# Weights by type made for all edges at once and staged by ScalarE, the fourth one-hot by ScalarE, the clears inside the loop's block

### What is the reference?

```python
v_src = V[src] + rel_v[edge_type].reshape(-1, H, DH)
...
ex = jnp.exp(logits - seg_max[dst])
denom = jax.ops.segment_sum(ex, dst, num_segments=n)
attn = ex / denom[dst]
agg = jax.ops.segment_sum(v_src * attn[..., None], dst, num_segments=n).reshape(n, D)
out = agg @ Wo + bo
```

### What does the change do?

The weights by type `e` become one buffer for all 832 columns of edges, filled by two VectorE operations of 128x6656 before the loop. In each visit ScalarE copies the visit's 128x64 of it into a slot `here`, which the `zs` matmuls read; these now come ahead of the `sums` matmuls. VectorE builds three one-hots, and ScalarE the fourth, as Relu(1 - |iota - rel|), two visits ahead. The two clears are done by GpSimd at the head of its part of the loop's block, and its additions wait for them.

```diff
--- before.py
+++ after.py
@@ -2360,12 +2360,16 @@
     with n:
         v = n.sb("v", [P, R, K4, D])
         hot = n.sb("hot", [P, R, K4, P])
-        e = n.sb("e", [P, R, K4, 2, H])
+        e = n.sb("e", [P, NU * K4, 2, H])
+        here = n.sb("here", [P, R, K4, 2 * H])
+        away = n.sb("away", [P, R, P])
+        minus = n.sb("minus_rel", [P, VMAX])
         sums = [n.ps(f"sums{b}", [P, P]) for b in range(R)]
         zs = [n.ps(f"zs{b}", [2 * H, P]) for b in range(R)]
         out, out_z = n.sb("out", [P, R, P]), n.sb("out_z", [2 * H, R, P])
-        v_in, hot_in, e_in, ready, summed, sums_out, added = (n.sems(x, R) for x in (
-            "v_in", "hot_in", "e_in", "ready", "summed", "sums_out", "added"))
+        v_in, hot_in, ready, summed, sums_out, added, apart, last_hot, here_in = (n.sems(x, R) for x in (
+            "v_in", "hot_in", "ready", "summed", "sums_out", "added", "apart", "last_hot", "here_in"))
+        e_in, turned_about, cleared = n.sem("e_in"), n.sem("turned_about"), n.sem("cleared")
         marks = net.marks
         with nc.Block() as block:
             @block.sync
@@ -2382,22 +2386,27 @@
             @block.vector
             def _(eng):
                 def build(i, b):
-                    eng.wait_ge(summed[slot(b)], nth(i, b))
-                    build_hot(net, eng, i, b, hot).then_inc(hot_in[slot(b)], 1)
+                    s = slot(b)
+                    eng.wait_ge(summed[s], nth(i, b))
+                    for k in range(K4 - 1):
+                        place = net.rel[:, bass.ds(i * TV + b, 1), k:k + 1].rearrange("p v k -> p (v k)")
+                        made = eng.tensor_scalar(hot[:, s, k, :], net.iota[:, :], place, None, ALU.is_equal)
+                    made.then_inc(hot_in[s], 1)
 
                 def weigh(i, b, unit):
                     s = slot(b)
                     u4 = bass.ds(unit * K4, K4)
-                    eng.wait_ge(summed[s], nth(i, b))
-                    mark(eng, marks)
-                    eng.tensor_tensor(e[:, s, :, 1, :], ex[:, u4, :], bc(net.type_f[:, u4].unsqueeze(2), [P, K4, H]), ALU.mult).then_inc(e_in[s], 1)
                     eng.wait_ge(v_in[s], nth(i, b) * 16 + 16)
+                    mark(eng, marks)
                     eng.tensor_tensor(v[:, s].rearrange("p k (h c) -> p k h c", h=H),
                                       v[:, s].rearrange("p k (h c) -> p k h c", h=H),
                                       bc(ex[:, u4, :].unsqueeze(3), [P, K4, H, DH]), ALU.mult).then_inc(ready[s], 1)
-                    eng.wait_ge(e_in[s], nth(i, b) * 2 + 1)
-                    eng.tensor_tensor(e[:, s, :, 0, :], ex[:, u4, :], e[:, s, :, 1, :], ALU.subtract).then_inc(e_in[s], 1)
-
+
+                eng.tensor_scalar(minus[:, :], net.rel[:, :, K4 - 1], -1.0, None, ALU.mult).then_inc(turned_about, 1)
+                every = [P, NU * K4, H]
+                eng.tensor_tensor(e[:, :, 1, :], ex[:, :, :], bc(net.type_f[:, :].unsqueeze(2), every), ALU.mult).then_inc(e_in, 1)
+                eng.wait_ge(e_in, 1)
+                eng.tensor_tensor(e[:, :, 0, :], ex[:, :, :], e[:, :, 1, :], ALU.subtract).then_inc(e_in, 1)
                 for b in range(2):
                     build(0, b)
                 for i, final in rolling(eng, last_turn(net, eng)):
@@ -2420,6 +2429,9 @@
                         at = to[:, bass.ds(base, P)]
                         eng.tensor_tensor(at, at, of[:, s, :], ALU.add).then_inc(added[s], 1)
 
+                for a in (acc, acc_z):
+                    eng.memset(a[:, :], 0.0).then_inc(cleared, 1)
+                eng.wait_ge(cleared, 2)
                 for i in turns(eng, turn_count(net, eng)):
                     bases = look_up_bases(net, eng, i)
                     for b in range(TV):
@@ -2427,9 +2439,28 @@
 
             @block.scalar
             def _(eng):
-                for i in turns(eng, turn_count(net, eng)):
+                def build(i, b):
+                    s = slot(b)
+                    eng.wait_ge(summed[s], nth(i, b))
+                    mark(eng, marks)
+                    eng.activation(away[:, s, :], net.iota[:, :], ACT.Abs, bias=minus[:, bass.ds(i * TV + b, 1)]).then_inc(apart[s], 1)
+                    eng.wait_ge(apart[s], nth(i, b) + 1)
+                    mark(eng, marks)
+                    eng.activation(hot[:, s, K4 - 1, :], away[:, s, :], ACT.Relu, bias=1.0, scale=-1.0).then_inc(last_hot[s], 1)
+
+                eng.wait_ge(turned_about, 1)
+                for b in range(2):
+                    build(0, b)
+                eng.wait_ge(e_in, 2)
+                for i, final in rolling(eng, last_turn(net, eng)):
+                    units = look_up_units(net, eng, i)
                     for b in range(TV):
                         s = slot(b)
+                        eng.wait_ge(summed[s], nth(i, b))
+                        mark(eng, marks)
+                        eng.activation(here[:, s], e[:, bass.ds(units[b] * K4, K4), :, :].rearrange("p u t h -> p u (t h)"), ACT.Copy).then_inc(here_in[s], 1)
+                        for visit in later(i, b, 2, final):
+                            build(*visit)
                         eng.wait_ge(summed[s], nth(i, b) + 1)
                         eng.wait_ge(added[s], nth(i, b) * 2)
                         eng.activation(out[:, s, :], sums[s][:, :], ACT.Copy).then_inc(sums_out[s], 1)
@@ -2441,15 +2472,17 @@
                     for b in range(TV):
                         s = slot(b)
                         eng.wait_ge(hot_in[s], nth(i, b) + 1)
+                        eng.wait_ge(last_hot[s], nth(i, b) + 1)
                         eng.wait_ge(sums_out[s], nth(i, b) * 2)
+                        eng.wait_ge(here_in[s], nth(i, b) + 1)
+                        mark(eng, marks)
+                        for k in range(K4):
+                            mm = eng.matmul(zs[s][:, :], here[:, s, k, :], hot[:, s, k, :],
+                                            start=(k == 0), stop=(k == K4 - 1))
                         eng.wait_ge(ready[s], nth(i, b) + 1)
                         mark(eng, marks)
                         for k in range(K4):
                             mm = eng.matmul(sums[s][:, :], v[:, s, k, :], hot[:, s, k, :], start=(k == 0), stop=(k == K4 - 1))
-                        eng.wait_ge(e_in[s], nth(i, b) * 2 + 2)
-                        mark(eng, marks)
-                        for k in range(K4):
-                            mm = eng.matmul(zs[s][:, :], e[:, s, k, :, :].rearrange("p t h -> p (t h)"), hot[:, s, k, :], start=(k == 0), stop=(k == K4 - 1))
                         mm.then_inc(summed[s], 1)
 
 
@@ -2681,7 +2714,6 @@
                 logits(net, met, dot, dec, dec_rows)
             segment_softmax(net, dot)
             acc, acc_z = layer.sb("acc", [P, NP]), layer.sb("acc_z", [2 * H, NP])
-            clear(net, "c3_", [acc, acc_z])
             edges_weighted(net, dot, v_rows, acc, acc_z)
             nodes_relational(net, acc, acc_z, x_row, out)
```

More of the change, by code:

```diff
@@ L2390, in weigh @@
                     u4 = bass.ds(unit * K4, K4)
-                    eng.wait_ge(summed[s], nth(i, b))
+                    eng.wait_ge(v_in[s], nth(i, b) * 16 + 16)
                     mark(eng, marks)
-                    eng.tensor_tensor(e[:, s, :, 1, :], ex[:, u4, :], bc(net.type_f[:, u4].unsqueeze(2), [P, K4, H]), ALU.mult).then_inc(e_in[s], 1)
-                    eng.wait_ge(v_in[s], nth(i, b) * 16 + 16)
                     eng.tensor_tensor(v[:, s].rearrange("p k (h c) -> p k h c", h=H),
```

### What does the profiler show before the change?

How to read it: one execution, slowest core, us unless ns; L and a number is a source line. 1 busy time by engine, 2 the same in 40 slices (tenths; PEclk the granted TensorE clock), 3 DMA queues, 4 the chain that set the end, 5 groups by cost and what they waited for, 6 DMA issues and landing times. The chain is left out here.

```text
span 7468.7 us, 115207 instructions
## 1 busy us (share of the span) xinstructions
PE 4104.3 (55%) x25577; PEld 3373.6 (45%) x25577; DVE 4319.9 (58%) x13033; ACT 665.2 (9%) x1645; POOL 4578.5 (61%) x4846
## 2 busy tenths in 40 slices
PE   0277777522222246666646666666266666219965
PEld 0166666512222235555525555542255555117744
DVE  5333333443333245555557777756687878559967
ACT  0111111100000000000010000002111111101112
POOL 1477777657777777777727777740377777116621
PEclk9755555555555567777768888877688888559977
DMA  2422222245555545555525555531599999404410
GB/s 83 152 53 53 52 53 52 67 115 150 149 149 148 151 138 167 168 169 166 170 85 148 147 148 149 147 99 33 173 292 291 292 290 293 108 17 124 124 45 13
DMA packets 958257, 1012.04 MB, mean 136 GB/s; under 512 B 402987, under 2 KB 716659, under 8 KB 957739
## 3 DMA queue, kind: packets, MB, share of 16 engines
q1 hardware_dynamic: 663683, 490.40, 24.5%
q0 software_dynamic: 177456, 452.60, 20.2%
q10 hardware_dynamic: 117024, 68.06, 2.9%
HBM read 829.40 MB, written 181.12 MB: 135 GB/s over the span
## 5 line engine op out<-in xcount | busy, mean ns | idle before, releaser
L1195 DVE TENSOR_SCALAR l_hot<-iota,rel 128x128 f32<-128x128 f32 x3328 | 771.4, 297 | 860.5 <-PE l_sums L1380 672.3
L1165 POOL DMA_INDIRECT l_msg<-hs,l_idx x832 | 844.0, 1014 | 289.3 <-issue 221.6
L1165 POOL DMA_INDIRECT l_kvs<-kv,l_idx x832 | 811.7, 976 | 283.2 <-issue 224.2
L1165 POOL DMA_INDIRECT l_xs<-x,l_idx x832 | 816.3, 981 | 269.0 <-issue 237.1
L814 POOL DMA_INDIRECT sorted_rows<-l_rows,l_to_i x832 | 808.3, 972 | 267.4 <-issue 228.1
L1165 POOL DMA_INDIRECT l_ks<-kvm,l_idx x832 | 787.6, 947 | 266.8 <-issue 204.0
L864 PE MATMUL l_q<-l_slab,l_pt 128*128 128x128 bf16 x2496 | 303.4, 311 | 773.6 <-DVE l_pt L760 773.5
L2127 PE MATMUL l_q<-l_slab,l_pt 128*128 128x256 bf16 x2496 | 418.6, 310 | 373.3 <-DVE e_met L2089 372.7
L864 PEld LDWEIGHTS l_q<-l_slab,l_pt 128*128 128x128 bf16 x2496 | 248.7, 144 | 828.4 <-DVE l_pt L760 553.3
L1380 PE MATMUL l_sums<-l_hot,l_msg 128*128 128x128 f32 x1664 | 426.1, 438 | 255.8 <-DMA l_msg<-hs,l_idx 255.8
L1036 PE MATMUL l_backs<-l_low,l_back 128*128 128x128 f32 x2080 | 406.2, 364 | 250.8 <-DVE l_low L986 250.2
(11 more groups left out here) (408 smaller groups left out, 8254.9 us busy)
## 6 DMA issues: line engine op xcount, KB each, us to landing
l_ea<-in_ea SPq DMA_DIRECT2D x416, 256.0 KB, 2.7
l_places<-rel_rows SPq DMA_DIRECT2D x624, 128.0 KB, 3.3
l_back<-sorted_rows SPq DMA_DIRECT2D x260, 264.0 KB
v_rows<-l_ks ACTq DMA_DIRECT2D x208, 256.0 KB
l_v<-v_rows SPq DMA_DIRECT2D x208, 256.0 KB, 2.6
l_slab<-q_parts SPq DMA_DIRECT2D x416, 96.0 KB
l_slab<-x_parts SPq DMA_DIRECT2D x208, 96.0 KB, 3.2
l_slab<-m_parts SPq DMA_DIRECT2D x208, 96.0 KB
```

Of the source, the lines that this page charges most:

```text
L1165: return eng.indirect_dma_start(out=out, out_offset=None, in_=table, in_offset=bass.IndirectOffsetOnAxis(ap=idx, axis=0))
L1195: made = eng.tensor_scalar(hot[:, slot(b), k, :], net.iota[:, :], place, None, ALU.is_equal)
```

### How fast was the old version?

| | |
|---|---|
| median of three runs | 7471.57 us (7469.57 to 7474.89) |
| profiled execution, its own time | 7470.43 us |
| its span | 7468.7 us |
| this loop (first to last weighting by type) | 6696.3 to 7138.6 us, 208 visits |
| PE, share of the whole span | 55% |
| DVE | 58% |
| ACT | 9% |
| POOL | 61% |

### Faster or slower?

New time over old: 1.0314, so slower.

The changed kernel takes 7709.63 us (median of 4 runs, 7703.05 to 7713.61) against 7473.23 us for the kernel before (4 runs, 7469.57 to 7480.52): a ratio of 1.0314, with a 95% interval from 1.0296 to 1.0332. It is about 236 us slower.

A forecast was written before the change was run, and what follows sets the result against it. The prediction took the wait between ScalarE and TensorE as the bound: 2.07 + 0.85 = 2.92 us a visit, 208 x (2.92 - 2.12) = 166 us more, head zero, giving 7637 us (range 7595 to 7730 us).

The forecast's parts named there:

- circle: Mid-loop: TensorE's next visit waits for ScalarE's staging, behind both copies of the last visit's sums; 166 us more over 208 visits.
- The rivals: Follow-up runs' other explanations for the slower loop, ScalarE's added work or the matmul groups' order; the prediction gave them no chance.
- granted clock: In the loop: may fall from 1.00 with TensorE idle a quarter of the time; fills the upper part of the range.
- relief of VectorE: In the loop: a fourth of the one-hots and both small weightings leave VectorE; worth at most 10 us.
- The head: First clear to first matmul, 17 us before: clears leave, two large weightings enter, 15 to 19 us in all; taken as zero.
- the cost of a visit: In the loop: 2.07 us of TensorE work plus 0.85 us of standing still, 2.92 us instead of 2.12 us.
- The copies and the staging: Between two visits: TensorE stands still over both copies of the sums and the staging on ScalarE, 0.70 us.
- The hand-overs: Between two visits: address work and hand-overs between engines, estimated at 0.15 us a visit.
- the two large weightings: In the head: two operations of 128x6656 enter the path before the first matmul, some 7 to 8 us each.

### Why was the prediction right, and what it mis-sized?

**The main cause.** ScalarE works in order, and the changed kernel puts the staging of visit b+1 behind the copies of visit b's sums, which wait for the last matmul of visit b; TensorE's visit b+1 waits for that staging. This circle was forecast, and it is shown: with the staging moved one visit ahead on ScalarE, and no operation taken away, the kernel took 7479.21 us instead of 7709.63 us (0.9997 of the kernel before instead of 1.0314), and the loop, from its first to its last matmul record, 432.2 us instead of 669.4 us. With the two groups of matmuls swapped, the value sums first, so that the staging is needed 1.09 us later, and ScalarE untouched, the kernel took 7500.55 us (ratio 1.0028).

**The rivals.** ScalarE's load is not the main cause: with its fourth one-hot given back to VectorE the visit stayed at 2.99 us and the kernel took 7686.49 us (ratio 1.0276), and with the staging ahead ScalarE did all its new work with TensorE full. Giving the one-hot back did shorten the loop by 24 us, though, which is the part of the granted clock, below.

**The relief of VectorE is worth little.** The forecast was at most 10 us, as TensorE needs 2.07 us a visit whatever VectorE does. With the circle opened, by staging one visit ahead, the loop took 432.2 us against 442.8 us before: 10.6 us. The short waits of TensorE of before (0.2 to 0.5 us in some visits) are gone there, which fits the relief; no run relieved VectorE alone. The head took back some of it; in whole runs that kernel has a ratio of 0.9997 (0.9987 to 1.0007) to the one before.

**The step that was mis-sized** is the cost of a visit, forecast as 2.92 us, and with it the 166 us that the loop was to lose; it lost 226.6 us. Three parts make up what it lost:

- In mid-turn a visit takes 2.98 us (seven of them from 6839.84 to 6860.73 us). The copies and the staging came out as forecast: from the start of the first copy to the end of the staging 0.57 us (6947.43 to 6948.00), where 0.59 us were reckoned. The hand-overs were put at 0.15 us, an estimate with no row behind it, and from the end of the staging to the next matmul alone are 0.26 us (6948.00 to 6948.26). 208 x (2.98 - 2.12) = 179 us.
- At the edge of a turn ScalarE first loads the next eight unit numbers into registers (in the trace a load of mostly 0.55 us and 0.17 us of register work), and only then stages. Before, ScalarE needed no unit numbers in this loop; now the load lies in the circle. The edge takes 3.90 us (6860.73 to 6864.63), 0.92 us above the others: 25 times that is 23 us. The forecast did not have this term.
- The granted clock fell. In 100 us stretches from 6800 to 7300 us, inside the loop, the records show 0.93 to 0.98 for the 1.00 of before, and many groups of eight matmul records at half speed (1.78 and 2.02 us for 1.03 and 1.16 us). Added up, the groups at half clock last 27.4 us longer than at full clock, against 2.6 us in the first visits before: 25 us. The kernel with the fourth one-hot back on VectorE had clock 1.00 from 6800 to 7300 us, and its loop took 645.6 us.

These are 179 + 23 + 25 = 227 us, for 226.6 us measured. The kernel took 7709.63 us where 7637 us was forecast, inside the range of 7595 to 7730 us, and that is in part luck. The forecast had named the clock as what fills the upper part of its range, but the clock makes up only 25 of these 73 us; the rest comes from the hand-overs, the turn's edge, the head and the time outside this part of the kernel, to which the forecast had given little or nothing.

**The head was not neutral.** The stretch from the first clear to the first matmul was forecast to stay as long as it was, and took 5.1 us more. The forecast had counted the two large weightings there and left out the negation of 128x384 for ScalarE's one-hot, which comes ahead of them and took 5.82 us. It was held by the clear beside it: with the clears in a block of their own ahead of the loop it took 0.50 us. The Trainium skill bears on this, in "SBUF — State Buffer", section "Who interferes with whom": a VectorE operation such as `tensor_scalar`, where it runs in a mode with two ports, and a GpSimd operation exclude each other for a whole instruction, while a `tensor_tensor` with two SBUF inputs collides only with a GpSimd operation that reads SBUF. By that rule most of the 5.8 us is a wait. The traces agree with both halves, though they do not show the negation's mode: the negation took 5.82 us beside a clear and 0.50 us alone, and the first weighting of 128x6656, a `tensor_tensor` with both inputs in SBUF, took 7.07 us beside the second clear, which only writes, and 7.08 us with no clear beside it. The forecast's allowance for such a weighting, up to 8 us, was not needed.

**What stays open.** Of the 239.6 us between the two profiled spans, 3.6 us lie ahead of everything that the change touches, and the first clear of the other runs came anywhere from 6688.7 to 6697.0 us, so that is no effect to explain. The 4.3 us after the loop (330.6 for 326.3 us) were not followed up; in the traces of the four other kernels this time was 328.4 to 332.7 us. And why the clock fell with the fourth one-hot on ScalarE, and not without it, is open.

### What carries over to other kernels?

When an engine that only cleans up behind another gets a task that the other waits for, look at its order in the program: a task for visit b+1 behind a wait for the end of visit b joins the engines into one chain, however idle each of them is. Issue such a task ahead of that wait, or let the consumer do other work first; moving the staging gave back 230 us of 7710 us, swapping the matmuls nearly as much. And when two busy engines share a limit (here 97.4 and 97.7 us of 100), relieving one is worth only the small distance to the other.

### What did the runs show of the hardware?

- TensorE's granted clock fell in a loop in which no idle time behind the first visits was longer than 1.8 us, with TensorE busy for about 70 us of 100. Past the first visits the half-speed groups (the 1.2 GHz level) all begin with the first or second group behind the gap of about 1.78 us at a turn's edge, at 12 of 25 edges. A loop with 1.68 us at the edges, the same 0.9 us between visits and TensorE about as busy (68 to 69 us) kept 1.00 from 6800 to 7300 us. Why these two differ isn't settled.
- A VectorE `tensor_scalar` of 128x384 took 5.82 or 5.83 us beside a GpSimd clear of 5.64 us, in four traces, and 0.50 us alone, in one: a small operation can cost the length of a large one on another engine.
